# A macaron layer on eight cores: norms transposed on TensorE, first sum rebuilt from its inner rows, first quarters in a new order

## What was changed

- In stage A the first five tiles have their first and second norms transposed by matmuls against the identity into banks 6 and 7, and ScalarE copies them out. The other tiles keep the DMA transpose.
- The 20 K units of the first five tiles run in the order of tile plus quarter, and the 20 V units follow, quarter by quarter.
- u is no longer stored. The 128 inner rows of the first ffn (`chT`) are, and B2 reloads x itself and adds the first ffn's output with one more matmul at the end of each output unit. The next x load waits for the second norm only.
- The statistics of the second norm are taken as each quarter of u is added.
- In B2 the third norm is transposed on TensorE, in two halves, into the score buffer of the next head; the gate and the small transpose of the gated rows use it too.
- The gate takes one exponential of eight logits and fewer VectorE instructions.
- In B2 the units of the output projection and the loads that serve them are spread differently over the heads.

```diff
+KFIRST = sorted(((t, q) for t in range(G) for q in range(4)), key=lambda u: (u[0] + u[1], u[0]))
+def stage_units(d):
+    return [u for u in KFIRST if u[0] + u[1] == d]
+def tx(f):
+    return 2 * f - 1 if f else 0
+def tu(f):
+    return 2 * f + 2 if f < G - 1 else 2 * G - 1
+def pe_t(e, K, n, src, ln):
+    S = K.S
+    e.wait_ge(S.ln_ap, ln)
+    for q in range(4):
+        if 4 * n + q >= 2:
+            e.wait_ge(S.x_ev, 4 * n + q - 1)
+        for c in range(4):
+            i = e.matmul(K.bank(6 + q % 2, c * 128, c * 128 + 128),
+                         src[:, (4 * q + c) * 128:(4 * q + c + 1) * 128], K.id_sb[:],
+                         start=True, stop=True)
+        i.then_inc(S.x_mm, 1)
+def act_t(e, K, n, out):
+    S = K.S
+    for q in range(4):
+        e.wait_ge(S.x_mm, 4 * n + q + 1)
+        e.activation(out[:, q * 512:(q + 1) * 512], K.bank(6 + q % 2), AF.Copy).then_inc(S.x_ev, 1)
...
 def pe_phase_a(e, K, R):
+    for d in range(G):
+        f, u = d + 1, stage_units(d)
+        if f < G:
+            pe_tx(e, K, f)
+        pe_tu(e, K, R, d)
+        if f < G:
+            pe_gate_a(e, K, f)
+        pe_k(e, K, R, u[0][0], u[0][1])
...
+    for d in range(G, G + 3):
+        for t, qd in stage_units(d):
+            pe_k(e, K, R, t, qd)
+    for qd in range(4):
+        f = G + qd // 2
+        for t in range(G):
...
+            pe_v(e, K, R, t, qd)
...
+def sp_x(e, K, R, f):
+    if f + 2 < R.NT:
+        e.wait_ge(K.S.ln_ap, ln2(R, f))
+        e.dma_start(out=K.xu[f % 2][:], in_=K.xd[f + 2]).then_inc(K.ld_x[f % 2], 16)
...
-def pool_st_u(e, K, R, f):
+def pool_st_c(e, K, R, f):
     if f >= R.OFF:
-        e.wait_ge(K.S.y_add, 4 * f + 4)
-        e.dma_start(out=K.us[f - R.OFF], in_=K.xu[f % 2][:]).then_inc(K.st_u[f % 2], 16)
+        e.wait_ge(K.S.c_ev, f + 1)
+        e.dma_start(out=K.cTd[f - R.OFF], in_=K.chT[:]).then_inc(K.S.st_c, 16)
...
 def pe_o(e, K, R, i, qd, c0, c1):
...
-                     K.w(K.w1, qd, c), start=(c == 0), stop=(c == NCH - 1))
+                     K.w(K.w1, qd, c), start=(c == 0), stop=False)
     if c1 == NCH:
-        m.then_inc(S.o_mm, 1)
+        if qd == 0:
+            e.wait_ge(K.ld_c[i % 2], 16 * (i // 2 + 1))
+        e.matmul(K.bank(5 + g % 2), K.cu[i % 2], K.bs_sb[:, qd * 512:(qd + 1) * 512],
+                 start=False, stop=True).then_inc(S.o_mm, 1)
...
+def region(K, n):
+    return K.ps[:, (n % 2) * 1024:(n % 2) * 1024 + 1024]
+def pe_x3(e, K, R, j, x, n):
+    S = K.S
+    e.wait_ge(S.x3_ap, j + 1)
+    region_free(e, K, R, n)
+    for c in range(8):
+        m = e.matmul(region(K, n + 1)[:, c * 128:(c + 1) * 128],
+                     K.x3[:, (8 * x + c) * 128:(8 * x + c + 1) * 128], K.id_sb[:],
+                     start=True, stop=True)
+    m.then_inc(S.x3_mm, 1)
+def act_x3(e, K, R, j, x, n):
+    S = K.S
+    e.wait_ge(S.x3_mm, 2 * j + x + 1)
+    if j >= 1:
+        e.wait_ge(S.g_mm, R.NT + j)
+    e.activation(K.x3T[:, x * 1024:(x + 1) * 1024], region(K, n + 1), AF.Copy).then_inc(S.x3_ev, 1)
...
 def pe_phase_b2(e, K, R):
...
+            if f3 and h < 2:
+                pe_x3(e, K, R, i - 3, h, n)
+            if f3 and h == 2:
+                pe_gate_b(e, K, R, i - 3, n)
...
+            if h < 6 and o2:
+                pe_o(e, K, R, i - 2, 1 + h // 2, 9 * (h % 2), 9 + 7 * (h % 2))
+            if h >= 6 and o1:
+                pe_o(e, K, R, i - 1, 0, 10 * (h % 2), 10 + 6 * (h % 2))
+            if h == 6 and f3:
+                pe_c_b(e, K, R, i - 3, n)
...
 def sp_u(e, K, R, i, s):
...
-    e.dma_start(out=K.uq[g % 2], in_=K.us[i][:, s * 512:(s + 1) * 512]).then_inc(K.ld_u[g % 2], 16)
+    e.dma_start(out=K.uq[g % 2], 
+                in_=K.xd[R.OFF + i][:, s * 512:(s + 1) * 512]).then_inc(K.ld_u[g % 2], 16)
```

More of the change, by code:

```diff
@@ L150, in __init__ @@
         self.s2_sb = tab[:, MAXT * 64:2 * MAXT * 64]
+        self.cu = [tab[:, 2048 + 128 * j:2176 + 128 * j] for j in range(2)]
         self.uq = [tab[:, 1024 * j:1024 * j + 1024].bitcast(F32) for j in range(2)]
@@ L348, in pe_gate_a, with pe_tx, pe_tu, pe_ya @@
     e.wait_ge(S.ld_ga, 16)
-    e.wait_ge(S.t_xn, 16 * (f + 1))
+    if f < G:
+        e.wait_ge(S.x_ev, 4 * tx(f) + 4)
+    else:
+        e.wait_ge(S.t_xn, 16 * (f - G + 1))
     if f >= 1:
         e.wait_ge(S.y_add, 4 * f)
+    if 1 <= f < G:
+        e.wait_ge(S.x_ev, 4 * tu(f - 1) + 4)
+    if f == G:
+        e.wait_ge(S.x_ev, 4 * tu(G - 1) + 4)
     pe_gate(e, K, f, 6, K.xnT)
-def pe_y01_a(e, K, f):
+def pe_t(e, K, n, src, ln):
     S = K.S
[L357 to L363, removed]
-    S = K.S
[L365 to L368, removed]
+    e.wait_ge(S.ln_ap, ln)
[7 more added lines that the diff above has]
+        i.then_inc(S.x_mm, 1)
+def pe_tx(e, K, f):
+    if f >= 1:
+        e.wait_ge(K.S.y_add, 4 * f)
+    pe_t(e, K, tx(f), K.xn[0], ln1(f))
+def pe_tu(e, K, R, f):
+    e.wait_ge(K.S.y_add, 4 * f + 4)
+    pe_t(e, K, tu(f), K.xn[1], ln2(R, f))
+def pe_ya(e, K, f, s):
+    S = K.S
+    if s == 0:
+        e.wait_ge(S.ld_bs, 16)
+        e.wait_ge(S.c_ev, f + 1)
+    if s >= 2:
+        e.wait_ge(S.y_add, 4 * f + s - 1)
+    pe_y(e, K, s, 7 - s % 2)
 def pe_unit(e, K, r, t, qd, w):
     S = K.S
-    e.wait_ge(S.t_un, 16 * (t + 1))
+    if t < G:
+        e.wait_ge(S.x_ev, 4 * tu(t) + 4)
+    else:
+        e.wait_ge(S.t_un, 16 * (t - G + 1))
     if r >= 6:
@@ L394, in pe_v @@
     pe_unit(e, K, v_unit(R, t, qd), t, qd, K.w2)
[L397 to L410, removed]
-def pe_phase_a(e, K, R):
[L414 to L423, removed]
-            pe_v(e, K, R, t, 0)
[L425 to L438, removed]
+def pe_phase_a(e, K, R):
+    S = K.S
+    e.wait_ge(S.ld_cst, 80)
+    pe_tx(e, K, 0)
+    pe_gate_a(e, K, 0)
+    pe_c(e, K, 0, 6)
+    for s in range(4):
+        pe_ya(e, K, 0, s)
+    for d in range(G):
[3 more added lines that the diff above has]
+        pe_tu(e, K, R, d)
+        if f < G:
+            pe_gate_a(e, K, f)
+        pe_k(e, K, R, u[0][0], u[0][1])
+        if f < G:
+            pe_c(e, K, f, 6)
+        if d >= 1:
+            pe_k(e, K, R, u[1][0], u[1][1])
+        if f < G:
+            pe_ya(e, K, f, 0)
+            pe_ya(e, K, f, 1)
+        if d >= 2:
+            pe_k(e, K, R, u[2][0], u[2][1])
+        if f < G:
+            pe_ya(e, K, f, 2)
+            pe_ya(e, K, f, 3)
+        if d >= 3:
+            pe_k(e, K, R, u[3][0], u[3][1])
+    for d in range(G, G + 3):
[4 more added lines that the diff above has]
+        for t in range(G):
+            if qd % 2 == 0 and t == 0:
+                pe_gate_a(e, K, f)
+            if qd % 2 == 0 and t == 1:
+                pe_c(e, K, f, 6)
+            if qd % 2 == 0 and t >= 2:
+                pe_ya(e, K, f, t - 2)
+            pe_v(e, K, R, t, qd)
+            if qd % 2 == 0 and t == 4:
+                pe_ya(e, K, f, 3)
+    for t in range(G, R.NT):
+        f = t + 2
+        if f < R.NT:
+            pe_gate_a(e, K, f)
+        pe_k(e, K, R, t, 0)
+        if f < R.NT:
+            pe_c(e, K, f, 6)
+        for qd in range(1, 4):
+            pe_k(e, K, R, t, qd)
+            if f < R.NT:
+                pe_ya(e, K, f, qd - 1)
+        if t < R.NT - 4:
+            pe_v(e, K, R, t, 0)
+        if f < R.NT:
+            pe_ya(e, K, f, 3)
@@ L439, in pe_phase_a @@
         if t < R.NT - 4:
-            for qd in range(4):
+            for qd in range(1, 4):
                 pe_v(e, K, R, t, qd)
@@ L488, in pe_scores @@
         e.wait_ge(S.a_exp, n - 1)
+    j = a - R.NQ - 3
+    if j >= 0 and h in (1, 2):
+        e.wait_ge(S.x3_ev, 2 * j + h)
+    if j >= 0 and h == 3:
+        e.wait_ge(S.g_cp, j + 1)
+    if j >= 0 and h == 7:
+        e.wait_ge(S.c_ev, R.NT + j + 1)
     q = K.qT[a % 2][:, h * 128:(h + 1) * 128]
@@ L499, in pe_scores @@
     if full:
[L500 to L506, removed]
+        if masked(R, a) + h >= 1:
+            e.wait_ge(S.a_sel, masked(R, a) + h)
         x = e.matmul(K.bank(4, (n % 4) * 128, (n % 4) * 128 + 128), q,
@@ L580, in pe_o @@
         m = e.matmul(K.bank(5 + g % 2), K.oT[i % 2][:, c * 128:(c + 1) * 128],
-                     K.w(K.w1, qd, c), start=(c == 0), stop=(c == NCH - 1))
+                     K.w(K.w1, qd, c), start=(c == 0), stop=False)
     if c1 == NCH:
-        m.then_inc(S.o_mm, 1)
+        if qd == 0:
[11 more added lines that the diff above has]
+    m.then_inc(S.x3_mm, 1)
 def pe_gate_b(e, K, R, j, n):
     S = K.S
[L589 to L592, removed]
-def pe_c_b(e, K, R, j, n):
-    edges_read(e, K, R, n)
-    pe_c(e, K, R.NT + j, 4)
+    region_free(e, K, R, n)
+    e.wait_ge(S.x3_ev, 2 * j + 2)
+    out = region(K, n + 1)[:, 0:GAW]
+    for c in range(NCH):
+        i = e.matmul(out, K.x3T[:, c * 128:(c + 1) * 128],
+                     K.gA_sb[:, c * GAW:(c + 1) * GAW], start=(c == 0), stop=(c == NCH - 1))
+    i.then_inc(S.g_mm, 1)
+def pe_c_b(e, K, R, j, n):
+    S = K.S
+    region_free(e, K, R, n)
+    e.wait_ge(S.g_ch, R.NT + j + 1)
```

(266 more changed lines are left out.)

218 lines of the change are left out of this document (75 added, 143 removed).

## The computation

```python
x = x + 0.5 * ffn(layernorm(x))      # x: (4, 4096, 2048) f32
x = x + attn(layernorm(x))           # 16 heads of 128, rotary, causal window of 1024
x = x + 0.5 * ffn(layernorm(x))      # the same ffn weights

def ffn(x):                          # 8 experts, rank 16, top 2
    probs = softmax(x @ gate_w.T)
    w, sel = top_k(probs, 2); w = w / sum(w)
    combine = zeros.at[sel].add(w)
    h = einsum('td,erd->ter', x, lora_A)
    return einsum('ter,te,eor->to', h, combine, lora_B) * 2.0
```

## The kernel as it stood

| what | before |
|---|---|
| median of 3 runs | 1818.63 us (1814.41 to 1821.79) |
| the profiled execution's own time | 1806.53 us |
| its span on the slowest core (core 6, even) | 1804.9 us |
| spans of the 8 cores | 1746.9 to 1804.9 us |
| TensorE matmul busy | 1381.2 us (77%) |
| VectorE / ScalarE / GpSimd busy | 926.0 / 641.5 / 401.6 us |
| hardware DMA queue of the transposes (q1) | 495184 packets, 56.0% of 16 engines |
| memory read / written | 154.75 / 83.89 MB |

### Its profile

How to read it: one execution, slowest core, us unless ns; L and a number is a source line. 1 busy time by engine, 2 the same in 40 slices (tenths; PEclk the granted TensorE clock), 3 DMA queues, 4 the chain that set the end, 5 groups by cost and what they waited for, 6 DMA issues and landing times.

```text
span 1804.9 us, 29356 instructions; the slowest of 8 cores (1746.9 to 1804.9 us)
## 1 busy us (share of the span) xinstructions
PE 1381.2 (77%) x8168; PEld 708.3 (39%) x8316; DVE 926.0 (51%) x1968; ACT 641.5 (36%) x1351; POOL 401.6 (22%) x789
## 2 busy tenths in 40 slices
PE   0147797998789899598899999737687877777882
PEld 0023343443334344244455455423344434444441
DVE  1534433643554561144567778613465666666663
ACT  1333421111111112334455556523353543444531
POOL 0000121111212211211113434431111222332321
PEclk9978899899889999799999999958899899999996
DMA  9899974898998867757999999997999998999982
GB/s 218 246 266 259 246 163 149 160 178 170 165 176 193 195 173 236 256 103 150 174 182 196 182 193 204 187 227 168 170 177 194 177 187 170 177 201 167 173 181 90
DMA packets 554294, 337.49 MB, mean 187 GB/s; under 512 B 489232, under 2 KB 499472, under 8 KB 546448
## 3 DMA queue, kind: packets, MB, share of 16 engines
q1 hardware_dynamic: 495184, 181.63, 56.0%
q0 software_dynamic: 44160, 124.52, 25.8%
q10 hardware_dynamic: 14784, 29.36, 5.4%
HBM read 154.75 MB, written 83.89 MB: 132 GB/s over the span
## 4 chain that ended last, share of the span: by engine, by line
DMA 36%; SPq 20%; PE 17%; DVE 12%; issue 9%; ACT 5%; POOL 1%; ACTq 1%; DVEq 0%; POOLq 0%
DMA work<-work 20%; SPq L1473 19%; PE ps_all L378 8%; DMA xu<-x_ext 6%; DMA u_s<-xu 4%; DMA xu<-wq 3%; PE ps_all L580 3%; DVE stat L657 3%; DVE nm L839 3%; ACT work L1092 2%; DMA tab<-u_s 2%; PE ps_all L459 2%; PE ps_all L328 2%; PE ps_all L496 1%; DVE work L674 1%
## 5 line engine op out<-in xcount | busy, mean ns | idle before, releaser
L378 PE MATMUL ps_all<-w,work 128*128 128x512 bf16 x2251 | 523.0, 390 | 23.8 <-ACT w L997 21.0
L1092 ACT ACTIVATE work<-ps_all,nm 128x1024 bf16<-128x1024 f32 (+7 forms) x288 | 273.6, 951 | 429.9 <-DVE nm L839 247.9
L839 DVE TENSOR_REDUCE nm<-ps_all 128x1 f32<-128x1024 f32 (+7 forms) x288 | 292.4, 1016 | 126.8 <-PE ps_all L512 109.1
L378 PEld LDWEIGHTS ps_all<-w,work 128*128 128x128 bf16 x2304 | 228.6, 100 | 302.4 <-issue 49.4
L580 PE MATMUL ps_all<-w,work 128*128 128x512 bf16 x1104 | 281.5, 394 | 11.3 <-DMA work<-work 4.9
L459 PE MATMUL ps_all<-w,work 128*128 128x512 bf16 x1109 | 265.6, 383 | 20.8 <-DVE w L819 18.6
L657 DVE BATCH_NORM_STATS2 stat<-xu 128x6 f32<-128x512 f32 x216 | 138.9, 685 | 122.5 <-DMA xu<-x_ext 111.5
L496 PE MATMUL ps_all<-w,work 128*128 128x512 bf16 (+3 forms) x520 | 143.5, 356 | 35.2 <-ACT work L1092 34.7
L535 PE MATMUL ps_all<-w,work 128*128 128x128 bf16 x1856 | 139.5, 224 | 26.4 <-DMA work<-work 13.1
L459 PEld LDWEIGHTS ps_all<-w,work 128*128 128x128 bf16 x1152 | 107.5, 98 | 132.6 <-issue 23.0
L580 PEld LDWEIGHTS ps_all<-w,work 128*128 128x128 bf16 x1152 | 110.9, 101 | 122.9 <-issue 25.1
(11 more groups left out here) (72 smaller groups left out, 1300.8 us busy)
## 6 DMA issues: line engine op xcount, KB each, us to landing
xu<-x_ext SPq DMA_DIRECT2D x18, 1024.0 KB, 6.4
u_s<-xu POOLq DMA_DIRECT2D x18, 1024.0 KB, 6.6
tab<-u_s SPq DMA_DIRECT2D x72, 256.0 KB, 4.7
y<-work POOLq DMA_DIRECT2D x72, 256.0 KB, 4.8
w<-wk ACTq DMA_DIRECT2D x16, 1024.0 KB, 11.6
xu<-wq SPq DMA_DIRECT2D x16, 1024.0 KB, 6.7
w<-wv ACTq DMA_DIRECT2D x12, 1024.0 KB, 9.9
unT_s<-work POOLq DMA_DIRECT2D x18, 512.0 KB, 3.5
```

The source lines that it names most:

```text
L378: i = e.matmul(K.bank(r % 6), K.unT[t % G][:, c * 128:(c + 1) * 128], K.w(w, qd, c), start=(c == 0), stop=(c == NCH - 1))
L839: e.reduce_max(K.nm[:, n % 4:n % 4 + 1], reg[:, 0:128 * len(kv)], axis=AX, negate=True).then_inc(S.a_max, 1)
L1092: e.activation(K.p[n % 3][:, 0:w], K.ps[:, (n % 2) * 1024:(n % 2) * 1024 + w], AF.Exp, bias=K.nm[:, n % 4:n % 4 + 1], accum_out=K.sums[:, ...
```

## Measured

Faster: a run takes 7.4% less time than it did.

The changed kernel takes 1686.59 us in the median, against 1818.32 us (with one more execution than in the table above); the ratio is 0.9261, with a 95% interval of 0.922 to 0.9302. The spans of the eight cores went from 1746.9 to 1804.9 us to 1653.9 to 1676.6 us, and the slowest is now core 4, again an even one. From the page of the kernel after: span, busy time, memory traffic, and the shares of the chain that ended last.

The account below looks back on a forecast made before the run. TensorE was taken to carry the kernel once fed, with gains only where it starves: 80 us, 25 us and 45 us, summing to 150 us, less a little. Forecast 1680 us, between 1615 and 1755 us.

Parts of the forecast that it names:

- the start: First five tiles: K quarters begin as their weights arrive, ten transposes leave the DMA queues; ends near 260 us, 80 us saved.
- the steady projection stage: Nine tiles of about 36 us: without the store, TensorE's 32 to 33 us should bind, saving 25 us.
- the second attention pass: TensorE transposes remove the 61 us wait for the third norm but add 36 us of TensorE work; net 45 us.
- a little taken off: Whole kernel: deduction from the 150 us sum because cores share memory and waits that go uncover others.
- the weight load: In the start: 28 weight pieces and five x tiles, about 34.6 MB, need some 159 us at 218 GB/s.
- The rival: Second attention pass: four new score-buffer uses per tile, 3 us each, cost 216 us; near 1840 us; slower given 0.05.
- The 195 us: Gain elsewhere in the kernel that the forecast set against the 216 us loss, ending near 1840 us.

## Review

### Why the total came out near the forecast, and two of its three parts did not

The kernel went from 1818.3 to 1686.6 us. The forecast was 1680 us: 80 us from the start, 25 us from the steady projection stage and 45 us from the second attention pass, a little taken off. Measured over the four even cores, whose spans are the longest, the start gave 25.3 us, the steady part 50.0 us and the stretch of the output projection in the second pass 42.9 us, with 2.9 us more in the tail behind it.

**The main cause** is the store of u, which stood between one tile's first sum and the load of the tile two later, whose first norm VectorE does ahead of the next sum. With this store alone left out of the kernel before, the first stage ended 62.3 us earlier, 17.4 us of them in the start, and the kernel took 1731.0 us against 1798.4 us on the same chip. With the store put back into the changed kernel, and the load back behind the transpose on its queue, 74.4 of the 75.3 us were lost.

**The steady part was forecast at 25 us and gave 50 us.** That the store and the load stand in series, and that TensorE binds without the store, was right. The size was not: TensorE's own need was put at 32 to 33 us per tile, and it is 29.5 us (core 4). The busy time read from the trace of before, 133 of 150 us, was time at a mean clock of 0.94; without the stalls, TensorE was busy for all of the same 150 us at 1.00. A busy time that holds stalls is too large a price for the same work without them.

**The start was forecast at 80 us and gave 25 us, most of it for another reason.** Two steps failed. The first five tiles of the kernel before were taken to be through near 345 us; by the gate that opens the next part they are through at 303 us, which is 42 us of the miss. And the weight load was taken to be what remains, up to 260 us; the changed kernel was through at 278 us. With half of each weight piece loaded that mark was 274.0 us, and 273.3 and 274.3 us in two runs that loaded all of the weights. What remains is the work of one tile after the other: about 28 us for each, with TensorE waiting for ScalarE's copies (25 us from 49 to 194 us) and VectorE, at a mean granted clock of 0.79. On core 4 the long run of units did begin at 159 us, where the sum of the weight load had it, but 30 units were left then and not 26, with gates and sums between them, and they took 123 us. The gain itself was put down to the new order of the K units and to transposes taken off the queues; with the store of u put back these gave 6.3 us, and the store alone 17.4 us.

**The second attention pass was forecast at 45 us and gave 43 to 46 us** (36 us by the three even cores that agree), but not for the reason given. The wait for the transposed third norm did go, yet the transposes on TensorE, put into the kernel before with only the earlier norm and gate that go with them, gave 23.1 us in the output stretch. The rest came only together with the changes that were left out of the sum (earlier loads, a shorter gate, another spread). With the DMA transpose put back into the changed kernel the stretch took 564.4 us, longer than the 527.0 us of before, and 568.8 us with the gate out of the score buffers too. So the new order depends on the early transpose; the pieces do not add up one by one.

**The rival, that four more uses of the score buffers hold up the scores by 216 us, did not come.** The waits it names are there: on core 4, 20 us of the transposes for the exponential and 20 us of the scores for the copies. They are some 40 us, and less than what went: before, the gate and the small transpose waited for 76 us there. The 195 us that the forecast set against the 216 us has no working; its own parts add up to 150 us.

So the total was right in part by luck: the start was too large by 55 us and the steady part too small by 25 us, the 12 us that were taken off for other waits absorbed some of the rest, and the store paid for most of both parts.

### What to carry to other kernels

A store that must finish before its buffer is loaded again can set the period of a pipelined loop without looking large: 6.3 us in a tile of 36 us was worth 62 us in the stage, start and steady part together. Look in the chain of waits for a store followed by a load into the same buffer; keeping a small factor (128 rows here) and rebuilding the sum where it is needed takes the store off. And before a start is called bound by loads, see whether its engines wait for them: here the DMA share was 0.76, and with half of the weight bytes the start ended no earlier than in two runs with all of them.

### What the runs showed of the hardware

The granted clock fell in short stalls of TensorE. On core 4 of the kernel before, the timeline of TensorE (start, us, line, work, count, idle before) shows two groups of 80 matmuls; ahead of the first, TensorE waited for the first sum:

```profile
318.32 1.19 PE L342 MATMUL ps_all<-bs_sb,chT 128*128 128x512 bf16 x2 [6.38 <-DVE xu L733]
319.30 19.02 PE L378 MATMUL ps_all<-w,work 128*128 128x512 bf16 x80
...
350.46 17.43 PE L378 MATMUL ps_all<-w,work 128*128 128x512 bf16 x80
```

The granted clock was 0.50 from 318.3 to 322.0 us, behind the stall, and 1.00 from 325 us on. The 80 matmuls behind the stall take 1.6 us longer than the later 80. The mean clock over the nine steady tiles was 0.93, and 0.99 with the store left out. So this stall cost more than its length. Of the two levels, 1.2 and 2.4 GHz, 0.50 is the lower, and a mean of 0.79 in the start mixes both. The Trainium skill, "TensorE: Matmul & The Clock Gate", Part 1, says that the default state is throttled and that activity releases the throttle; the 0.50 behind this stall and the 1.00 later in the same run of matmuls agree.

The time of one and the same load, 1 MB of x, varied widely in the chains: 6.3 us in the steady part of the kernel before, 14.5 us in its start, and about 13 us in the steady part with the store put back into the changed kernel. What slowed it was not tried.
